# A cross-attention and FFN kernel on one core: both tiles of the normalised x turned by DMA, three stages moved a quarter forward, a cast replaced

### What does this kernel compute?

```python
# x: (64, 256, 1024)  ctx: (64, 256, 1024)  w, u: (1024,)   all float32
x = x + wkv(w, u, k=layernorm(x), v=ctx)     # a scan over the 256 steps, for each of 1024 channels:
                                             # y = (A*p + E*v) / (A*q + E), running sums p and q
xn = layernorm(x)
out    = xn @ W.T                            # W: 1024 x 1024
probs  = softmax(xn @ gate_w.T)              # 8 experts
w2, i2 = top_k(probs, 2); w2 /= sum(w2)
h      = einsum('th,erh->etr', xn, A)        # rank 16 for each expert
lora   = einsum('etr,eor->to', h * (16 * w2 spread over i2), B)
x = x + out + lora
```

### What was edited?

Tile 0 of the normalised x takes the way of tile 1: `x_half` has a half for each tile, ACT rounds (`half_x`), POOL subtracts (`rest_x`), and SP issues two transposing DMAs for each tile (`turn_x`, now on the sync engine); `turn_x` on PE, `high_x` and `low_x` are gone. The first norms, the transposes of y with the residuals, and the second norms each come one quarter earlier. The order of the DMAs on SP changes. The cast of the expert numbers becomes a multiply-add on the same two elements, with a column that holds zero. In quarters 0 and 2 the transposes of e (`turn_keys`) go ahead of the second pair of scans (`early`). The loop runs five times instead of six, and ten steps more stand behind it. `b_rows`, of the setup, now shares its memory with `x_half`.

```diff
-        with eng.Fori(0, (NB - 4) // UNROLL) as i:
+        with eng.Fori(0, (NB - 4) // UNROLL - 1) as i:
             for k in range(UNROLL):
                 step(Batch(i, 3 + k, NB))
-        for s in range(NB - 1, NB + 3):
+        for s in range(NB - 1 - UNROLL, NB + 3):
...
-        x_half = sb("x_half", [P, 2, H], F16)
+        x_half = sb("x_half", [P, J, 2, H], F16)
-        b_rows = sb("b_rows", [P, NE, CH * R])
+        b_rows = x_half[:, 0].rearrange("p m h -> p (m h)").bitcast(F32).rearrange("p (e n) -> p e n", e=NE)
...
-            def turn_second(b):
-
-                wait(sp, S["out_summed"], b.ago(1).count(4, 4))
+            def turn_x(b, j):
+
+                wait(sp, S["out_summed"], b.ago(1).count(4, 2 * j + 2))
                 for part, ready in enumerate(("half_ready", "rest_ready")):
-                    wait(sp, S[ready], b.count(1, 1))
-                    sp.dma_start_transpose(x_parts[:, part, 1], x_half[:, part]).then_inc(S["x_moved"], 16)
+                    wait(sp, S[ready], b.count(2, j + 1))
+                    sp.dma_start_transpose(x_parts[:, part, j], x_half[:, j, part]).then_inc(x_moved[j], 16)
 
             def step(s):
-                if s.ago(-1).real:
-                    load_x(s.ago(-1), 1)
                 if s.ago(3).real:
                     store(s.ago(3), 1)
-                if s.ago(2).real:
-                    turn_second(s.ago(2))
-                if s.ago(-1).real:
-                    wait(sp, S["v_turned"], s.count(PAIRS, 0))
-                    load_ctx(s.ago(-1))
-                    move_e(s.ago(-1))
-                if s.ago(2).real:
-                    store(s.ago(2), 0)
                 if s.loop is None and s.number == 1:
                     sp.wait_ge(S["set_split"], SETUP)
                 if s.ago(-2).real:
                     load_x(s.ago(-2), 0)
+                if s.ago(-1).real:
+                    wait(sp, S["v_turned"], s.count(PAIRS, 0))
+                    load_ctx(s.ago(-1))
+                if s.ago(2).real:
+                    turn_x(s.ago(2), 1)
+                if s.ago(-2).real:
+                    load_x(s.ago(-2), 1)
+                if s.ago(-1).real:
+                    move_e(s.ago(-1))
+                if s.ago(1).real:
+                    turn_x(s.ago(1), 0)
+                if s.ago(2).real:
+                    store(s.ago(2), 0)
 
 
             load_ctx(Batch(None, 0, NB))
             load_x(Batch(None, 1, NB), 0)
             move_e(Batch(None, 0, NB))
+            load_x(Batch(None, 1, NB), 1)
...
-            def rest_x(b):
-
-                wait(pool, S["half_ready"], b.count(1, 1))
-                nc.gpsimd.tensor_tensor(x_half[:, 1, :], xn[:, 1, :], x_half[:, 0, :], ALU.subtract).then_inc(S["rest_ready"], 1)
+            def rest_x(b, j):
+
+                wait(pool, S["half_ready"], b.count(2, j + 1))
+                nc.gpsimd.tensor_tensor(x_half[:, j, 1, :], xn[:, j, :], x_half[:, j, 0, :], ALU.subtract).then_inc(S["rest_ready"], 1)
 
             def step(s):
                 for q in range(PAIRS):
-                    if q == 0 and s.ago(2).real:
-                        rest_x(s.ago(2))
                     last = (s, q - 1) if q else (s.ago(1), PAIRS - 1)
                     if last[0].real:
                         quotient(*last)
+                    if q == 0 and s.ago(2).real:
+                        rest_x(s.ago(2), 1)
+                    if q == 2 and s.ago(1).real:
+                        rest_x(s.ago(1), 0)
...
-                if j == 0:
-                    wait(act, S["x_turned"], b.ago(1).count(2, 2))
-                else:
-                    wait(act, S["rest_ready"], b.ago(1).count(1, 1))
+                wait(act, S["rest_ready"], b.ago(1).count(2, j + 1))
...
-            def half_x(b):
-
-                wait(act, S["xn_ready"], b.count(2, 2))
-                wait(act, S["x_moved"], b.ago(1).count(32, 32))
-                nc.scalar.activation(x_half[:, 0, :], xn[:, 1, :], ACT.Copy).then_inc(S["half_ready"], 1)
+            def half_x(b, j):
+
+                wait(act, S["xn_ready"], b.count(2, j + 1))
+                wait(act, x_moved[j], b.ago(1).count(32, 32))
+                nc.scalar.activation(x_half[:, j, 0, :], xn[:, j, :], ACT.Copy).then_inc(S["half_ready"], 1)
...
-            def high_x(b, j, h):
-                wait(act, S["x_turned"], b.count(2, h + 1))
-                nc.scalar.activation(x_hi[:, j, HC * h:HC * h + HC, :],
-                                     yx_ps[h][:, :].rearrange("p (c t) -> p c t", c=HC),
-                                     ACT.Copy).then_inc(S["hi_ready"], 1)
...
-                    if q in (0, 1) and s.ago(-1).real:
-                        first_norm(s.ago(-1), q)
-                    if q == 2 and s.ago(1).real:
-                        second_norm(s.ago(1), 0)
-                    if q == 3 and s.ago(1).real:
-                        high_x(s.ago(1), 0, 0)
-                        high_x(s.ago(1), 0, 1)
-                        second_norm(s.ago(1), 1)
-                        half_x(s.ago(1))
-
+                    if q == 0 and s.ago(-1).real:
+                        first_norm(s.ago(-1), 1)
+                    if q in (1, 2) and s.ago(1).real:
+                        second_norm(s.ago(1), q - 1)
+                        half_x(s.ago(1), q - 1)
+                    if q == 3 and s.ago(-2).real:
+                        first_norm(s.ago(-2), 0)
+
+            first_norm(Batch(None, 0, NB), 0)
...
-                    wait(pe, S["lo_ready"], b.ago(1).count(2, h + 1))
+                    wait(pe, S["x1_ready"], b.ago(1).count(4, 2 + h + 1))
...
-            def turn_x(b, j, h):
-
-                wait(pe, S["xn_ready"], b.count(2, j + 1))
-                wait(pe, S["x1_ready"], b.count(4, 2 + h + 1))
-                for c in range(HC):
-                    k = HC * h + c
-                    mm = nc.tensor.transpose(yx_ps[h][:, c * P:c * P + P], xn[:, j, k * P:k * P + P], ident[:, :])
-                mm.then_inc(S["x_turned"], 1)
-
             def project(b, j):
 
-                if j == 0:
-                    wait(pe, S["lo_ready"], b.count(2, 2))
-                else:
-                    wait(pe, S["x_moved"], b.count(32, 32))
+                wait(pe, x_moved[j], b.count(32, 32))
...
-                        if q in (1, 2) and s.ago(1).real:
-                            turn_y(s.ago(1), q - 1, h)
-                        if q == 3 and s.ago(1).real:
-                            turn_x(s.ago(1), 0, h)
+                        if q in (0, 1) and s.ago(1).real:
+                            turn_y(s.ago(1), q, h)
...
-            def low_x(b, j, h):
-                at = x_lo[:, j, HC * h:HC * h + HC, :]
-                wait(dve, S["hi_ready"], b.count(2, h + 1))
-                nc.vector.tensor_tensor(at, yx_ps[h][:, :].rearrange("p (c t) -> p c t", c=HC),
-                                        x_hi[:, j, HC * h:HC * h + HC, :], ALU.subtract).then_inc(S["lo_ready"], 1)
...
-                            nc.vector.tensor_copy(rt[:, 0:2], top_i[:, 0:2]).then_inc(S["number_ready"], 1)
+                            nc.vector.scalar_tensor_tensor(rt[:, 0:2], top_i[:, 0:2], 1.0, expert_ps[:, 0:1].to_broadcast([P, 2]),
+                                                           ALU.mult, ALU.add).then_inc(S["number_ready"], 1)
...
-                    early = s.real and not ffn.real
+                    early = s.real and (not ffn.real or o == 0)
...
-                        residual(s.ago(1), 0, 0)
-                        residual(s.ago(1), 0, 1)
-                    if q == 3 and s.ago(1).real:
-                        low_x(s.ago(1), 0, 0)
-                        low_x(s.ago(1), 0, 1)
+                        residual(s.ago(1), 1, 0)
+                        residual(s.ago(1), 1, 1)
                     if coming[0].real and not early:
                         turn_keys(*coming)
                     mix_row()
@@ -883,9 +858,9 @@
                     if coming[0].real:
                         turn_values(*coming)
                     scaled_row()
-                    if q == 2 and s.ago(1).real:
-                        residual(s.ago(1), 1, 0)
-                        residual(s.ago(1), 1, 1)
+                    if q == 0 and s.ago(1).real:
+                        residual(s.ago(1), 0, 0)
+                        residual(s.ago(1), 0, 1)
 
             steps(dve, step)
```

More of the change, by code:

```diff
@@ L218, in wkv_ffn @@
             den_ready share_ready num_added num_ready log_ready r_ready y_first y_ready y_turned x1_ready ln2_step xn_ready
-            x_turned hi_ready lo_ready half_ready rest_ready x_moved hl_ready top_ready index_ready number_ready top_scaled e2_ready log_sum first_ready second_ready mixed
+            half_ready rest_ready hl_ready top_ready index_ready number_ready top_scaled e2_ready log_sum first_ready second_ready mixed
             hw_ready hwt_turned hwhi_ready hwlo_ready out_summed out_ready""".split()
```

(1 more changed line is left out.)

### What did one profiled run look like?

One profiled execution on the slowest core, in us unless ns is written; L12 is line 12 of the kernel. 1 busy time (PEld: TensorE's weight loads), 2 busy tenths in 40 slices (PEclk: granted clock), 3 DMA queues, 4 the chain that ended last, 5 costly groups with the idle time before them and its releaser, 6 DMA issues.

```text
span 2018.5 us, 40447 instructions
## 1 busy us (share of the span) xinstructions
PE 1896.5 (94%) x11738; PEld 1068.9 (53%) x11738; DVE 1897.9 (94%) x4280; ACT 1634.0 (81%) x3417; POOL 1426.0 (71%) x1353
## 2 busy tenths in 40 slices
PE   3199999999999999999999999999999999999999
PEld 2155555555555555555555555555555555555554
DVE  7899999999999989999999999999999999999982
ACT  5688888888888878888878888878888878888862
POOL 1677777777777767777767777767777767777760
PEclk9599999999999999999999999999999999999999
DMA  7456566556566656656656666656655655655621
GB/s 209 109 129 176 158 145 174 163 139 172 163 142 169 167 136 169 164 146 166 170 135 168 169 152 156 177 136 162 174 154 148 175 150 149 174 162 141 171 82 53
DMA packets 326201, 310.42 MB, mean 154 GB/s; under 512 B 159913, under 2 KB 292009, under 8 KB 325937
## 3 DMA queue, kind: packets, MB, share of 16 engines
q1 hardware_dynamic: 325936, 307.39, 58.7%
HBM read 139.50 MB, written 67.11 MB: 102 GB/s over the span
## 4 chain that ended last, share of the span: by engine, by line
DVE 63%; issue 18%; PE 11%; POOL 3%; ACT 1%; SPq 1%; DMA 1%; DVEq 0%; POOLq 0%
DVE q_ps L753 12%; DVE den L763 8%; DVE p_ps L753 7%; DVE past_sb L753 5%; DVE xb L778 5%; DVE xb L770 4%; DVE v_t L729 4%; DVE num L763 4%; DVE e_t L729 4%; POOL ek L367 3%; DVE x_parts L784 3%; PE out_ps L616 3%; PE out_ps L617 3%; PE out_ps L618 3%; DVE rt L809 2%
## 5 line engine op out<-in xcount | busy, mean ns | idle before, releaser
L616 PE MATMUL out_ps<-w_hi,x_parts 128*128 128x512 f16 x2048 | 778.6, 380 | 0.0
L617 PE MATMUL out_ps<-w_lo,x_parts 128*128 128x512 f16 x2048 | 778.2, 380 | 0.0
L618 PE MATMUL out_ps<-w_hi,x_parts 128*128 128x512 f16 x2048 | 778.1, 380 | 0.0
L367 POOL TENSOR_TENSOR ek<-e_t,grow 128x512 f32<-128x512 f32 x256 | 327.1, 1278 | 452.3 <-DVE e_t L729 452.3
L753 DVE TENSOR_TENSOR_SCAN q_ps<-own_ps,ek 128x255 f32<-128x255 f32 x512 | 325.2, 681 | 35.8 <-POOL ek L367 34.0
L375 POOL TENSOR_TENSOR ekv<-ek,v_t 128x512 f32<-128x512 f32 x256 | 326.4, 1275 | 30.6 <-DVE v_t L729 5.8
L395 POOL TENSOR_TENSOR y_t<-num,den 128x510 f32<-128x510 f32 x256 | 325.0, 1269 | 19.2 <-ACT den L495 9.4
L618 PEld LDWEIGHTS out_ps<-w_hi,x_parts 128*128 128x128 f16 x2048 | 200.8, 98 | 243.1 <-issue 2.7
L616 PEld LDWEIGHTS out_ps<-w_hi,x_parts 128*128 128x128 f16 x2048 | 204.3, 100 | 173.0 <-issue 1.9
L617 PEld LDWEIGHTS out_ps<-w_lo,x_parts 128*128 128x128 f16 x2048 | 200.9, 98 | 173.7 <-issue 1.9
L763 DVE SCALAR_TENSOR_TENSOR den<-ek,rho,q_ps 128x255 f32<-128x255 f32 x512 | 223.0, 477 | 5.0
(11 more groups left out here) (124 smaller groups left out, 3669.3 us busy)
## 6 DMA issues: line engine op xcount, KB each, us to landing
xb<-in_x_dram SPq DMA_DIRECT2D x128, 512.0 KB, 5.2
ctx_sb<-in_ctx_dram SPq DMA_DIRECT2D x256, 256.0 KB, 4.9
e_quad<-e_nat SPq DMA_DIRECT2D x1024, 64.0 KB, 2.0
out_dram<-xb SPq DMA_DIRECT2D x128, 512.0 KB, 3.3
xb<-in_L_ffn_W_dram SPq DMA_DIRECT2D x1, 2048.0 KB, 9.3
x_parts<-x_half SPq DMA_TRANSPOSE x128, 3.1
xn<-in_L_ffn_W_dram SPq DMA_DIRECT2D x1, 1024.0 KB, 11.4
x_parts<-in_L_ffn_W_dram SPq DMA_DIRECT2D x1, 1024.0 KB, 13.4
```

The costliest lines, as they stand in the source:

```text
L367: nc.gpsimd.tensor_tensor(ek[:, i], e_t[:, i], grow[:, 2 * q:2 * q + 2, :], ALU.mult).then_inc(S["ek_ready"], 1)
L616: nc.tensor.matmul(out_ps[o][:, :], x_hi[:, j, k, :], w_hi[:, k, at], start=(k == 0), stop=False)
L617: nc.tensor.matmul(out_ps[o][:, :], x_hi[:, j, k, :], w_lo[:, k, at], start=False, stop=False)
L618: nc.tensor.matmul(out_ps[o][:, :], x_lo[:, j, k, :], w_hi[:, k, at], start=False, stop=False)
```

### How fast was the old version?

| | before |
|---|---|
| median of 3 runs (lowest to highest) | 2020.77 us (2020.55 to 2021.95) |
| profiled execution: its time, span of the core | 2020.35 us, 2018.5 us |
| PE busy | 1896.5 us, 94% |
| DVE busy | 1897.9 us, 94% |
| ACT busy | 1634.0 us, 81% |
| POOL busy | 1426.0 us, 71% |
| DMA queue q1, share of 16 engines | 58.7% |
| PE busy from 0 to 100 us (the setup) | 23.7 us of 100 |
| granted TensorE clock, mean; from 150 us on | 0.983; 1.00 |
| `top_i` cast of 2 elements (L809), shortest, median, longest | 170, 458, 1332 ns |
| POOL `ek` (L367) waiting for DVE `e_t` (L729), in total | 452.3 us |
| transposing DMA, median from issue to landing | 3.1 us |

### Did it help?

Change in run time: -4.3%.

| | before | after |
|---|---|---|
| median (lowest to highest), 4 runs each | 2020.66 us (2019.77 to 2021.95) | 1933.45 us (1932.35 to 1939.2) |
| ratio after / before, 95% interval | | 0.9574 [0.9554, 0.9594] |
| profiled execution: its time, span | 2020.35 us, 2018.5 us | 1932.35 us, 1930.5 us |
| ten-step loop | six times | five times |

The kernel became 87 us faster. These are lines of the page after, then its busy time in the steady part (PE, PEld, DVE, ACT, POOL, clock, DMA share, GB/s).

The account below looks back on a forecast made before the run. The prediction took PE and DVE as both full, with PE setting the step after the change. Its terms summed as 2021 - 56 - 15 - 4 + 8 = 1954 us, with a range of 1932 to 1982 us.

Parts of the forecast that it names:

- PE and DVE are both full, and the smaller relief counts; PE then sets the step: Steady part: PE busy 391.8 and DVE 388.3 of 400 us; time falls only by what leaves both; PE then limits.
- The transposes of x cost PE 0.435 us a group, 56 us in all: Float32 transposes of x on PE: four widen a 0.215 us matmul distance to 0.65 us; 128 groups cost 56 us.
- The wait for the scaled row saves 15 us: PE waits 29.5 us in total before turning the scaled row; the row should come earlier, saving 15 us.
- The cast and the low half leave VectorE, some 165 us: DVE loses the split's second half, 82.6 us, and about 85 us of the cast's 106.9 us.
- One loop end fewer saves about 4 us: Ten-step loop: one end fewer saves about 4 us, as DVE stood 3.63 us at such an end.
- The DMAs land some 3 us before they are needed; 8 us for new waits: SP's two added transposing DMAs land some 3 us before PE's first projection needs them; all new waits allowed 8 us.
- VectorE's wait for GpSimd's key product: POOL's second subtraction per batch, about 2.1 us, delays its next key product, and DVE may wait for that.
- The way to the other side that I named: Tile 0's DMAs, behind sixteen moves of e on SP, land 1.5 us late in 64 batches: about 2045 us; slower 0.07.

### Why was the prediction right, and which of its terms were off?

**The main cause.** The kernel became 87 us faster (2020.66 to 1933.45 us) because two things left TensorE's steady batch: the float32 transposes of x (0.87 us) and the wait for the scaled row (0.68 us), less 0.26 us of a new wait. The scaled row is a row of the low-rank path that VectorE makes behind the cast of the two expert numbers and TensorE then transposes; the cast lasted until the GpSimd subtraction in flight had ended, 1.32 us at tile 0, where the multiply-add in its place takes 0.13 us. The batch went from 29.67 to 28.38 us. With the cast alone replaced in the kernel before, it took 1979.65 us beside 2018.84 us, so 39 us are the cast's. With eight idle transposes put back on TensorE the changed kernel took 1977.46 us, so 44 us hang on those. The earlier stages, the new order of the DMAs and the transposes of e ahead of the scans were not run apart, so what each of them adds stays open.

**"PE and DVE are both full, and the smaller relief counts; PE then sets the step": half right.** TensorE was busy for 394 us of 400 after the change, and its work put back cost 44 us. But two idle subtractions on VectorE (1.28 us in a batch), which then still idled 19.5 us of 400, cost 49 us. After the change neither engine's relief could be missed. What the traces show is that a later VectorE makes the store later at which the sync engine's queue starts, and with it the transposing DMAs that TensorE waits for (at both tiles together 0.79 in place of 0.26 us in a batch, which is 0.53 of the 0.78 us that the batch grew); that this is the whole of it wasn't isolated, and stays open.

**"The transposes of x cost PE 0.435 us a group, 56 us in all": right.** 0.87 us in each of 63 batches is 55 us. The group from which it was read was one of the transposes of y, of the same shape; those of x cost the same 0.44 us. Reading it from the distance between starts, and not from the 77.6 us busy, is what made it right.

**"The wait for the scaled row saves 15 us": the step that failed.** It saved 43 us. Two errors: the 29.5 us of idle time that I halved is counted from an end of the matmul ahead that is put too late by 0.16 us, so that TensorE really stood 0.61 us at tile 0 of nearly every batch; and I expected part of it to stay, though the cast's hold of 1.3 us is longer than the whole gap. The cast was taken for slow; that it ends with GpSimd's instruction, and so costs most at the tile where the 2.14 us subtraction runs, could have been read from the trace.

**"The cast and the low half leave VectorE, some 165 us": nearly.** The cast's group fell from 106.9 to 16.2 us, the low half's 82.6 us went, and VectorE's busy time fell by 142 us.

**"One loop end fewer saves about 4 us": a little low.** The loop ends stretched their batches by 19 us in all before and 12 us after: five ends of 3.1 to 5.1 us before, and after four of 2.5 to 3.1 us and 1.0 us where the loop is left. The one end fewer is worth what was said; the rest is that the others became shorter, and why was not tested.

**"The DMAs land some 3 us before they are needed; 8 us for new waits": too low.** TensorE's new wait came to 16 us. Tile 0's DMAs were late in 15 of 48 steady batches (0.15 us in a batch); the forecast named only these, and the DMAs of tile 1 were late in 11 (0.11 us), which it gave no term. It had also left out that the two DMAs of tile 1 keep the sync engine for 6.1 to 7.3 us where those of tile 0 mostly take 2.6 us. VectorE's wait for GpSimd's key product doubled as feared, from 34.0 to 67.8 us, and what of that TensorE paid for wasn't measured apart.

**The sum.** Forecast were 56 + 15 + 4 - 8 = 67 us; by these terms 55 + 43 + 7 - 16 = 89 us came (87 us by the medians). The time lay 1.45 us inside the lower end of the range, and that is in part luck: two gains were put too low by 28 and 3 us, and the loss, too low by 8 us, made up for some of it. The way to the other side that I named (late transposing DMAs of tile 0) was there, with 0.15 us instead of 1.5 us in a batch; its price of about 2045 us comes out as 2042 us by its own terms (2021 - 75 + 96). The stronger one went unnamed: with the cast left in, the changed kernel took 2051.0 us beside 2018.84 us, since the second subtraction on GpSimd then holds it at both tiles, 1.81 us on average.

### What carries over to other kernels?

Where a tiny VectorE copy or cast shows durations that range from 0.17 to 1.3 us, look which GpSimd instruction ends with it: the copy is being held, and a form of it that reads its second operand from PSUM may run free. Before work is handed to GpSimd, look for such copies, as each longer GpSimd instruction lengthens them. Read what TensorE loses from the distance between its starts, and when work goes from a full engine to a DMA queue, add up the queue's issues in order: a queue that issues for 24 of 28 us (17 of 30 before) has next to no slack, and every reader and writer of its last transfers has to be checked.

### What did the runs show of the hardware?

- A VectorE cast of 2 elements from SBUF to SBUF lasted from 0.17 us, with no GpSimd instruction in flight, to 1.33 us in the kernel before, and up to 1.95 us in the changed kernel with the cast put back. Where it was held, it ended 0.01 to 0.04 us after the GpSimd instruction in flight, in all but a few cases. The multiply-add with its second operand in PSUM took 0.12 to 0.16 us, mostly beside a GpSimd instruction.
- Two transposing DMAs of 128 x 1024 float16 kept the sync engine mostly for 2.6 us behind the small moves, and for 6.1 to 7.3 us behind the loads of the context. A move of 64 KB took 0.6 us to issue. With twice as many transposing DMAs, the median from issue to landing went from 3.1 to 3.9 us.
- A loop end, where all engines start the body anew, stretched its batch and the next by 3.1 to 5.1 us before and by 2.5 to 3.1 us after.
